# A fused GNN kernel: one small-statistics instruction for two tiles, and 20 instead of 8 dense groups inside the third convolution

## The chip, the cores and the metric

The kernel runs on one core of one Trainium2 chip. The metric is device time in microseconds (us) of one execution, the median of several. Five engines run their own instruction streams and meet at semaphores: PE (TensorE, the matmuls), DVE (VectorE), ACT (ScalarE), POOL (GpSimd) and SP (SyncE). Here SP issues the plain DMAs and POOL the indirect ones (gathers and scatters by row number).

## The reference

```python
# x: 50000 x 128 f32;  src, dst: 12500 edges, sorted by dst
def gin(x):                     # first layer, with a residual and a layer norm
    m = relu(concat(x[src], x[dst]) @ W_edge + b_edge)
    neigh = segment_sum(m, dst)
    return relu(((1 + eps) * x + neigh) @ W1 + b1) @ W2 + b2
x = layernorm(x + gin(x))
def graph_conv(f, W, b):
    h = (f * clip(deg_out, 1) ** -0.5) @ W
    return segment_sum(h[src], dst) * clip(deg_in, 1) ** -0.5 + b
y = relu(graph_conv(x, C1, c1)); y = relu(graph_conv(y, C2, c2)); y = relu(graph_conv(y, C3, c3))
out = layernorm(x + y)
```

A row that is nobody's `dst` has an empty sum: its output needs only its own row of `x` and constants. Everything is float32.

## The kernel before, in words

There are two kinds of work. A **tile** is 128 edges, and there are 98 (T). The tiles pass through four phases: `edge` (gather `x[src]` and `x[dst]`, the message matmul, the segment sum as a matmul with the 0/1 matrix `same`, the two-layer network, the residual, the first layer norm, store to `y_dram`), `conv1` and `conv2` (gather, segment-sum matmul "A", weight matmul "B", relu, store to `u_dram`), and `conv3`, which ends in the second layer norm and then has its rows scattered to `out` by POOL. A **dense group** is 384 rows of `x` treated as if they had no edges, and there are 131 (GROUPS), covering all 50000 rows. The scatter later overwrites the rows that have edges, so scatter number n may go only when the dense groups that hold its rows are in `out`.

The order on every engine is written out beforehand by step numbers. Each phase has T steps, a few drain steps and a gap. The tables `EDGE`, `CONV`, `CONV3` and `DENSE` say at which offset from its start a tile or a group has each stage; `steps` walks the step list and emits, per step, the stages with the largest offset first, then the dense stages, then (a second pass) the stages in `SECOND`. One tile starts per step. A dense group starts at a step in `dense_starts()`: every second step in the drains and gaps, `BETWEEN[phase]` of them spread over the 98 body steps of conv1 (26), conv2 (26) and conv3 (8), and what is left of the 131, one per two steps, behind the body of conv3: "the tail". In it only dense groups run on PE, DVE and ACT, beside POOL's scatters.

A dense group is: T (three transposes on PE, L368), T_out (ACT, L395), H (a matmul 128x384, L374), H_out (ACT, L400), O (six matmuls, L384 and L386), stats and aggregate (DVE, L422 and L427), square root (ACT, L404), reciprocal, dcov, y, dvar (DVE, L431 to L444), second root (ACT, L408), second reciprocal (DVE, L448), norm (ACT, L414), store (SP, L461).

A conv3 tile is: load of `yd` (SP, L655), A (PE, L582), A_out (DVE, L601, needs the A_out of the tile before it), B (PE, L591 and L592, needs A_out), add (DVE, L608), bn_stats (DVE, L612), bn_aggr (DVE, L615), square root `sd` (ACT, L639), reciprocal `rsd` (DVE, L618), `shift` (DVE, L621), norm (ACT, L644). An edge tile ends the same way: root (ACT, L524), reciprocal and shift (DVE, L561 and L564), norm (ACT, L530), store (SP, L570).

In the queue of POOL stand first the gathers of all four phases (L793), 14 tiles ahead at most, then the 98 scatters (L819), four tiles to a question whether their dense groups have landed. SP counts a landed group only when it issues the store of the group two behind it (`BEHIND`). SP also waits in its queue for a group's norm before it issues its store.

Of the kernel before, what the change touches and what calls it, by code (L numbers as in the profile page):

```python
# [8 lines left out]
P = 128  # L9
# [17 lines left out]
TP = TAIL // TR  # L27
DC = D + 1

RING = 7  # L30
HOTS = 8
STORES = 4
YDS = 14
# [2 lines left out]

PHASES = ["edge", "conv1", "conv2", "conv3"]
EDGE = {"T": 0, "T_out": 0, "M": 1, "M_out": 1, "N": 2, "N_out": 2, "H": 3, "H_out": 3, "O": 4,
        "add": 4, "stats": 5, "var": 5, "sd": 6, "rsd": 7, "shift": 7, "norm": 8, "store": 8}
CONV = {"scale": 0, "A": 1, "A_out": 2, "B": 3, "relu": 4, "store": 4}  # L40
CONV3 = {"yd": 0, "A": 1, "A_out": 2, "B": 3, "add": 4, "stats": 5, "var": 5, "sd": 6, "rsd": 7, "shift": 7, "norm": 8}
TILE = {"edge": EDGE, "conv1": CONV, "conv2": CONV, "conv3": CONV3}
DENSE = {"T": 0, "T_out": 1, "H": 2, "H_out": 3, "O": 4, "stats1": 5, "var1": 5, "sd1": 6, "rsd1": 7, "y": 7,
         "sd2": 8, "rsd2": 9, "norm": 10, "store": 11}
# [3 lines left out]

DRAIN = {"edge": 10, "conv1": 5, "conv2": 5, "conv3": 14}
GAP = {"edge": 4, "conv1": 7, "conv2": 7, "conv3": 106}  # L50
BETWEEN = {"conv1": 26, "conv2": 26, "conv3": 8}
ALONE = 4
ASK = 4
ASKS = -(-T // ASK)
# [35 lines left out]
def build(nc, x, src, dst, W_edge, b_edge, W1, b1, W2, b2, eps, C1, c1, C2, c2, C3, c3, out):  # L90
# [3 lines left out]
    with ctx:  # L94
# [3 lines left out]
        def sb(name, shape, dt=f32, scope=ctx):  # L98
            return scope.enter_context(nc.sbuf_tensor(name, shape, dt))
# [72 lines left out]
        relu_cb = sb("relu_cb", [P, 3, D])  # L172

        gx = sb("gx", [P, BODY, 2, D])
        xT = sb("xT", [P, RING, 2 * P])
        msg = sb("msg", [P, 2, D])
        aggT = sb("aggT", [P, 2, P])
        hT = sb("hT", [P, 2, 2 * P])
# [290 lines left out]


        def edge_pe(pe, n, stg):
            b, c = n % 2, n % RING
            if stg == "T":
                pe.wait_ge(gat[n % BODY], gathered("edge", n))
                wait(pe, S("e_x_out"), n)
                nc.tensor.transpose(pX[:, 0:P], gx[:, n % BODY, 0, :], ident[:, :])
                nc.tensor.transpose(pX[:, P:2 * P], gx[:, n % BODY, 1, :], ident[:, :]).then_inc(S("e_x"), 1)
            if stg == "M":
                pe.wait_ge(S("e_x_out"), n + 1)
                wait(pe, S("e_m_out"), n)  # L480
# [17 lines left out]
            if stg == "O":  # L498
                pe.wait_ge(S("e_h_out"), n + 1)
                wait(pe, S("e_o_out"), n)  # L500
                nc.tensor.matmul(pO[:, 0:2 * D], ones96[:, :], bsplit[:, 1:3, :].rearrange("p a d -> p (a d)"),
                                 start=True, stop=False)
                for a in range(2):
                    last = nc.tensor.matmul(pO[:, a * D:(a + 1) * D], hT[:, b, a * P:(a + 1) * P], W2s[:, :],  # L504
                                            start=False, stop=(a == 1))
                last.then_inc(S("e_o"), 1)

        def edge_act(act, n, stg):
            b, c = n % 2, n % RING
            if stg == "T_out":  # L510
                act.wait_ge(S("e_x"), n + 1)
                wait(act, S("e_h"), n - (RING - 1))
                nc.scalar.copy(xT[:, c, :], pX[:, 0:2 * P]).then_inc(S("e_x_out"), 1)
            if stg == "M_out":
                act.wait_ge(S("e_m"), n + 1)
                wait(act, S("e_n"), n - 1)
                nc.scalar.activation(msg[:, b, :], pM[:, 0:D], ACT.Relu).then_inc(S("e_m_out"), 1)
            if stg == "H_out":
                act.wait_ge(S("e_h"), n + 1)
                wait(act, S("e_o"), n - 1)  # L520
                nc.scalar.activation(hT[:, b, :], pH[:, 0:2 * P], ACT.Relu, bias=b1c[:, 0:1]).then_inc(S("e_h_out"), 1)
            if stg == "sd":
                act.wait_ge(S("e_var"), n + 1)
                nc.scalar.activation(sd[:, c, :], mv[:, c, :, 1], ACT.Sqrt, bias=epsc[:, 0:1]).then_inc(S("e_sd"), 1)  # L524
            if stg == "norm":
                slot = n % STORES
                act.wait_ge(S("e_shift"), n + 1)
                wait(act, stored[slot], stored_before("edge", n))
                for a in range(2):
                    last = nc.scalar.activation(yo[:, slot, a, :], res[:, c, a, :], ACT.Identity,  # L530
                                                scale=rs[:, c, a:a + 1], bias=shift[:, c, a:a + 1])
                last.then_inc(S("e_y"), 1)

        def edge_dve(dve, n, stg):
            b, c = n % 2, n % RING
            if stg == "N_out":
                dve.wait_ge(S("e_n"), n + 1)
                wait(dve, S("e_n_out"), n)
                wait(dve, S("e_h"), n - 1)

                nc.vector.scalar_tensor_tensor(aggT[:, b, :], col(cont, n), aggT[:, 1 - b, P - 1:P],
                                               pS[:, 0:P], ALU.mult, ALU.add).then_inc(S("e_n_out"), 1)
# [11 lines left out]
            if stg == "var":  # L554
# [1 line left out]
                for a in range(2):  # L556
                    last = nc.vector.bn_aggr(mv[:, c, a, :], st[:, c, a, :])
                last.then_inc(S("e_var"), 1)
            if stg == "rsd":
                dve.wait_ge(S("e_sd"), n + 1)  # L560
                nc.vector.reciprocal(rs[:, c, :], sd[:, c, :]).then_inc(S("e_rs"), 1)  # L561
            if stg == "shift":
                dve.wait_ge(S("e_rs"), n + 1)
                nc.vector.scalar_tensor_tensor(shift[:, c, :], mv[:, c, :, 0], -1.0, rs[:, c, :], ALU.mult, ALU.mult  # L564
                                               ).then_inc(S("e_shift"), 1)

        def edge_sp(sp, n, stg):
# [26 lines left out]

        def conv_dve(dve, c, n, stg):
            b, m, r = n % 2, n + (c - 1) * T, n % RING
            if stg == "A_out":
                dve.wait_ge(S("c_a"), m + 1)
                wait(dve, S("c_b"), m - 1)
                wait(dve, S("c_a_out"), m)  # L600
                nc.vector.scalar_tensor_tensor(aggT[:, b, :], col(cont, n), aggT[:, 1 - b, P - 1:P],  # L601
                                               (pX, pS)[b][:, 0:P], ALU.mult, ALU.add).then_inc(S("c_a_out"), 1)
            if c == 3:
# [9 lines left out]
                if stg == "var":  # L613
                    dve.wait_ge(S("c3_st"), n + 1)
                    nc.vector.bn_aggr(mv[:, r, 0, :], st[:, r, 0, :]).then_inc(S("c3_var"), 1)  # L615
                if stg == "rsd":
                    dve.wait_ge(S("c3_sd"), n + 1)
                    nc.vector.reciprocal(rs[:, r, 0:1], sd[:, r, 0:1]).then_inc(S("c3_rs"), 1)  # L618
                if stg == "shift":
                    dve.wait_ge(S("c3_rs"), n + 1)  # L620
                    nc.vector.scalar_tensor_tensor(shift[:, r, 0:1], mv[:, r, 0, 0:1], -1.0, rs[:, r, 0:1],  # L621
                                                   ALU.mult, ALU.mult).then_inc(S("c3_shift"), 1)

        def conv_act(act, c, n, stg):
            b, m, r = n % 2, n + (c - 1) * T, n % RING
            if stg == "scale" and c == 1:
                if n == 0:
                    act.wait_ge(S("v_scale"), 1)
                nc.scalar.activation(col(same, n), col(same, n), ACT.Identity, scale=scale[:, n:n + 1]
                                     ).then_inc(S("c1_scaled"), 1)  # L630
# [530 lines left out]
```

## Time and profile before

| what | value |
|---|---|
| time, median of 3 runs | 920.97 us (920.08 to 923.85) |
| the profiled execution: its own time, its span | 922.15 us, 920.4 us |
| PE, DVE, ACT, POOL busy | 87%, 79%, 75%, 62% of the span |
| mean granted TensorE clock | 0.976 |
| edge phase; conv1; conv2 (first to last A_out or gather of the phase) | to about 330; 348.6 to 471.1; 491.5 to 607.9 us |
| conv3, first to last A_out | 628.3 to 741.2 us |
| the tail, one dense group after the other | about 744 to 895 us |
| chain that ended last, by engine | PE 68%, DVE 14%, ACT 5%, DMA 4%, issue 4% |

Times are on the span's own clock. An engine's busy share is a mean over phases that differ, so what the change is worth has to be read phase by phase. Instructions on DVE and ACT overlap in the records (one starts before the last has ended), so what an instruction costs its engine is the distance from start to start.

### The profile page before, as it was taken

To read this page: it belongs to the slowest core of one execution; us is meant where nothing else is said; L and a number is where in the kernel's file an instruction comes from. 1 tells how busy PE (TensorE), PEld (TensorE's weight loads), DVE (VectorE), ACT (ScalarE), POOL (GpSimd) and SP (SyncE) were. 2 spreads that over 40 slices of the span, in tenths; PEclk is the share of its full clock that TensorE was granted. 3 is DMA by queue.
4 is the path that set the end of the run, shared out by engine and by line. 5 is a ranking of instruction groups with operands and counts; after the bars stand their busy time and mean duration, and the time that the engine had idled before them with its cause. 6 is when DMAs were issued, how large, how long until landed. Compare 5 with 4: busy or idle time off the path is not lost.

```text
span 920.4 us, 24186 instructions
## 1 busy us (share of the span) xinstructions
PE 799.9 (87%) x6260; PEld 708.2 (77%) x6260; DVE 723.9 (79%) x4200; ACT 693.9 (75%) x2292; POOL 570.7 (62%) x605
## 2 busy tenths in 40 slices
PE   0699999999999879999998999998877788888880
PEld 0699989999999868888877899977666666666760
DVE  3799999999998877667767777768989877777770
ACT  0388889889889878888877667667767678888871
POOL 3777766666664027777727777727777777774132
PEclk9999999999999999999999999999999999999995
DMA  2535445454442236666655666656445445555431
GB/s 69 167 90 155 130 144 169 132 177 136 150 139 86 87 121 177 188 175 192 194 163 176 193 196 194 195 168 181 137 136 143 122 146 177 185 180 162 146 109 42
DMA packets 119528, 138.70 MB, mean 151 GB/s; under 512 B 21278, under 2 KB 107515, under 8 KB 119396
## 3 DMA queue, kind: packets, MB, share of 16 engines
q1 hardware_dynamic: 100580, 99.32, 34.4%
q0 software_dynamic: 18816, 37.85, 15.9%
q8 instruction: 55, 0.90, 0.4%
q14 instruction: 77, 0.63, 0.2%
HBM read 79.84 MB, written 57.97 MB: 150 GB/s over the span
## 4 chain that ended last, share of the span: by engine, by line
PE 68%; DVE 14%; ACT 5%; DMA 4%; issue 4%; POOL 2%; SPq 1%; ACTq 0%; DVEq 0%; POOLq 0%
PE bank L384 11%; PE bank L386 9%; PE bank L374 7%; PE bank L592 6%; PE bank L582 5%; PE bank L504 4%; PE bank L495 4%; PE bank L1113 4%; ACT dhT L400 3%; PE bank L482 2%; DVE zout L439 2%; DMA u_dram<-uo 2%; PE bank L496 2%; PE bank L489 2%; PE bank L483 2%
## 5 line engine op out<-in xcount | busy, mean ns | idle before, releaser
L793 POOL DMA_INDIRECT gx<-in_x,idx x196 | 194.2, 991 | 82.6 <-issue 42.2
L793 POOL DMA_INDIRECT gx<-u_dram,idx x196 | 184.9, 943 | 92.5 <-issue 44.9
L384 PE MATMUL bank<-Ix,drT 128*128 128x129 f32 (+1 forms) x784 | 160.5, 287 | 33.0 <-ACT dhT L400 18.3
L384 PEld LDWEIGHTS bank<-Ix,drT 128*128 128x128 f32 (+1 forms) x784 | 119.1, 192 | 50.7 <-ACT dhT L400 46.4
L422 DVE BATCH_NORM_STATS2 dst<-bank 128x6 f32<-128x128 f32 x392 | 90.6, 287 | 80.0 <-PE bank L386 78.0
L386 PE MATMUL bank<-W2x,dhT 128*128 128x129 f32 (+1 forms) x784 | 152.2, 276 | 0.0
L819 POOL DMA_INDIRECT out<-same,idx x98 | 96.3, 983 | 74.9 <-SPq L468 47.8
L793 POOL DMA_INDIRECT gx<-y_dram,idx x98 | 92.5, 944 | 76.0 <-DMA y_dram<-yo 46.4
L414 ACT ACTIVATE zout<-zout,drs 128x128 f32<-128x128 f32 x392 | 126.9, 388 | 0.0
L582 PE MATMUL bank<-same,gx 128*128 128x128 f32 x588 | 117.1, 283 | 5.8 <-DMA gx<-u_dram,idx 5.4
L601 DVE SCALAR_TENSOR_TENSOR aggT<-cont,aggT,bank 128x128 f32<-128x128 bf16 x294 | 99.2, 337 | 28.2 <-PE bank L582 21.9
L386 PEld LDWEIGHTS bank<-W2x,dhT 128*128 128x128 f32 (+1 forms) x784 | 119.5, 193 | 0.0
L400 ACT ACTIVATE dhT<-bank,b1d 128x384 f32<-128x384 f32 x131 | 75.2, 574 | 53.6 <-PE bank L374 52.7
L439 DVE SCALAR_TENSOR_TENSOR zout<-bank,drs,kc 128x128 f32<-128x128 f32 x392 | 112.6, 343 | 0.0
L374 PE MATMUL bank<-drT,W1e 128*128 128x384 f32 (+1 forms) x262 | 106.0, 486 | 0.0
L582 PEld LDWEIGHTS bank<-same,gx 128*128 128x128 f32 x588 | 91.9, 197 | 8.7 <-DMA gx<-u_dram,idx 7.9
L395 ACT ACTIVATE drT<-bank,b2c 128x384 f32<-128x384 f32 x131 | 75.0, 572 | 21.2 <-PE bank L368 20.9
L591 PE MATMUL bank<-bsplit,ones 96*128 96x128 bf16 x294 | 66.6, 226 | 22.7 <-DVE aggT L601 16.1
L530 ACT ACTIVATE yo<-res,shift,rs 128x128 f32<-128x128 f32 x196 | 85.3, 486 | 0.0
L635 ACT ACTIVATE uo<-bank 128x128 f32<-128x128 f32 x196 | 52.1, 268 | 22.4 <-PE bank L592 12.5
L368 PEld LDWEIGHTS bank<-ident,xin 128*128 128x128 f32 x392 | 49.3, 141 | 22.2 <-issue 13.1
L368 PE MATMUL bank<-ident,xin 128*128 128x128 f32 x392 | 64.1, 273 | 0.0
(219 smaller groups left out, 2178.1 us busy)
## 6 DMA issues: line engine op xcount, KB each, us to landing
xin<-in_x SPq DMA_DIRECT2D x130, 192.0 KB
out<-zout SPq DMA_DIRECT2D x130, 192.0 KB, 2.2
y_dram<-yo SPq DMA_DIRECT2D x98, 128.0 KB
u_dram<-uo SPq DMA_DIRECT2D x196, 64.0 KB
dst_bc<-ids_dram SPq DMA_DIRECT2D x7, 896.0 KB
yd<-y_dram SPq DMA_DIRECT2D x98, 64.0 KB
src_bc<-ids_dram SPq DMA_DIRECT2D x7, 686.0 KB
gx<-in_x,idx POOLq DMA_INDIRECT x196
```

Source lines behind the costliest of these rows:

```text
L368: last = nc.tensor.transpose(g.into[:, k * w:(k + 1) * w], xin[0:w, g.xs, k * D:(k + 1) * D], ident[0:w, 0:w])
L374: nc.tensor.matmul(g.mid[:, 0:r * w], W1e[:, :], drT[:, b, 0:r * w], start=True, stop=True).then_inc(S("d_h"), 1)
L384: nc.tensor.matmul(g.out[0:w, k * DC:(k + 1) * DC], drT[:, b, k * w:(k + 1) * w], Ix[:, :], start=True, stop=False)
L386: last = nc.tensor.matmul(g.out[0:w, k * DC:(k + 1) * DC], dhT[:, b, k * w:(k + 1) * w], W2x[:, :], start=False, stop=True)
L400: nc.scalar.activation(dhT[:, b, 0:r * w], g.mid[:, 0:r * w], ACT.Relu, bias=b1d[:, 0:1]).then_inc(S("d_h_out"), 1)
L414: last = nc.scalar.activation(row, row, ACT.Identity, scale=drs2[0:w, s, k:k + 1])
L422: last = nc.vector.bn_stats(dst1[0:w, s, k, :], g.out[0:w, k * DC:k * DC + D])
L439: last = nc.vector.scalar_tensor_tensor(zout[0:w, s, k * D:(k + 1) * D], g.out[0:w, k * DC:k * DC + D], drs[0:w, s, k:k + 1], kc[0:w, :], ...
L582: nc.tensor.matmul((pX, pS)[b][:, 0:P], gx[:, n % BODY, 0, :], col(same, n), start=True, stop=True).then_inc(S("c_a"), 1)
L601: nc.vector.scalar_tensor_tensor(aggT[:, b, :], col(cont, n), aggT[:, 1 - b, P - 1:P], (pX, pS)[b][:, 0:P], ALU.mult, ALU.add).then_inc(S( ...
L793: return nc.gpsimd.indirect_dma_start(to, None, table, bass.IndirectOffsetOnAxis(ap=idx[:, column, n:n + 1], axis=0))
L819: nc.gpsimd.indirect_dma_start(out, bass.IndirectOffsetOnAxis(ap=idx[:, O_I, n:n + 1], axis=0), col(same, n), None, bounds_check=N - 1, oo ...
```

## The change

Two things. First, in `edge` and `conv3` the square root, the reciprocal and the shift are emitted only at odd tiles and treat two tiles at once (a slice of two ring slots). For that the ring of the statistics has 8 slots, where it had 7, `xT` gets a ring of its own of 5 slots, and the norm (and the edge store) stands one step later, at offset 9. Second, `BETWEEN["conv3"]` is 20, where it was 8.

```diff
-RING = 7
+RING = 8
+XR = 5
-        "add": 4, "stats": 5, "var": 5, "sd": 6, "rsd": 7, "shift": 7, "norm": 8, "store": 8}
+        "add": 4, "stats": 5, "var": 5, "sd": 6, "rsd": 7, "shift": 7, "norm": 9, "store": 9}
-CONV3 = {"yd": 0, "A": 1, "A_out": 2, "B": 3, "add": 4, "stats": 5, "var": 5, "sd": 6, "rsd": 7, "shift": 7, "norm": 8}
+CONV3 = {"yd": 0, "A": 1, "A_out": 2, "B": 3, "add": 4, "stats": 5, "var": 5, "sd": 6, "rsd": 7, "shift": 7, "norm": 9}
-BETWEEN = {"conv1": 26, "conv2": 26, "conv3": 8}
+BETWEEN = {"conv1": 26, "conv2": 26, "conv3": 20}
...
-        xT = sb("xT", [P, RING, 2 * P])
+        xT = sb("xT", [P, XR, 2 * P])
...
-                wait(act, S("e_h"), n - (RING - 1))
-                nc.scalar.copy(xT[:, c, :], pX[:, 0:2 * P]).then_inc(S("e_x_out"), 1)
+                wait(act, S("e_h"), n - (XR - 1))
+                nc.scalar.copy(xT[:, n % XR, :], pX[:, 0:2 * P]).then_inc(S("e_x_out"), 1)
...
+            pair = slice(r - 1, r + 1)
...
-                if stg == "rsd":
-                    dve.wait_ge(S("c3_sd"), n + 1)
-                    nc.vector.reciprocal(rs[:, r, 0:1], sd[:, r, 0:1]).then_inc(S("c3_rs"), 1)
-                if stg == "shift":
-                    dve.wait_ge(S("c3_rs"), n + 1)
-                    nc.vector.scalar_tensor_tensor(shift[:, r, 0:1], mv[:, r, 0, 0:1], -1.0, rs[:, r, 0:1],
+                if stg == "rsd" and n % 2 == 1:
+                    dve.wait_ge(S("c3_sd"), n // 2 + 1)
+                    nc.vector.reciprocal(rs[:, pair, 0], sd[:, pair, 0]).then_inc(S("c3_rs"), 1)
+                if stg == "shift" and n % 2 == 1:
+                    dve.wait_ge(S("c3_rs"), n // 2 + 1)
+                    nc.vector.scalar_tensor_tensor(shift[:, pair, 0], mv[:, pair, 0, 0], -1.0, rs[:, pair, 0],
                                                    ALU.mult, ALU.mult).then_inc(S("c3_shift"), 1)
...
-                if stg == "sd":
+                if stg == "sd" and n % 2 == 1:
                     act.wait_ge(S("c3_var"), n + 1)
-                    nc.scalar.activation(sd[:, r, 0:1], mv[:, r, 0, 1:2], ACT.Sqrt, bias=epsc[:, 0:1]
+                    nc.scalar.activation(sd[:, pair, 0], mv[:, pair, 0, 1], ACT.Sqrt, bias=epsc[:, 0:1]
                                          ).then_inc(S("c3_sd"), 1)
                 if stg == "norm":
-                    act.wait_ge(S("c3_shift"), n + 1)
+                    act.wait_ge(S("c3_shift"), n // 2 + 1)
```

The edge phase is edited in the same way. How the instructions then stand on DVE in the body of conv3: first before, in a stretch without a dense group, three steps (lines as in the kernel before).

```order
L601 SCALAR_TENSOR_TENSOR aggT<-cont,aggT,bank2 128x128
L621 SCALAR_TENSOR_TENSOR shift<-mv,rs 128x1
L615 BN_AGGR mv<-st 128x2
L618 RECIPROCAL rs<-sd 128x1
L612 BN_STATS st<-res 128x6
L608 SCALAR_TENSOR_TENSOR res<-bank1,yd 128x128
L601 SCALAR_TENSOR_TENSOR aggT<-cont,aggT,bank0 128x128
L621 SCALAR_TENSOR_TENSOR shift<-mv,rs 128x1
L615 BN_AGGR mv<-st 128x2
L618 RECIPROCAL rs<-sd 128x1
L612 BN_STATS st<-res 128x6
L608 SCALAR_TENSOR_TENSOR res<-bank3,yd 128x128
```

The changed kernel on DVE in the same body (its lines are 1 to 5 higher: L606 is A_out, L626 shift, L620 bn_aggr, L623 reciprocal, L423 and L428 the statistics of a dense group).

```order
L606 SCALAR_TENSOR_TENSOR aggT<-cont,aggT,bank0 128x128
L449 RECIPROCAL drs2<-dsd2 128x3
L626 SCALAR_TENSOR_TENSOR shift<-mv,rs 128x2
L620 BN_AGGR mv<-st 128x2
L617 BN_STATS st<-res 128x6
L613 SCALAR_TENSOR_TENSOR res<-bank3,yd 128x128
L606 SCALAR_TENSOR_TENSOR aggT<-cont,aggT,bank2 128x128
L423 BN_STATS dst1<-bank7 128x6 x3
L620 BN_AGGR mv<-st 128x2
L428 BN_AGGR dmv<-dst1 128x2 x3
L623 RECIPROCAL rs<-sd 128x2
L617 BN_STATS st<-res 128x6
```

A step has lost either its shift or its reciprocal, and the stages of a dense group come back every five steps, where it was every twelve. The groups in the body start at steps 11, 23, 35, 47, 60, 72, 84, 96 before, and at 3, 8, 13, 18, 23, 28, 33, 38, 43, 47, 52, 57, 62, 67, 72, 77, 82, 87, 92, 96 now.

On PE in the body of conv3, before: the last matmul of one group's O (L386) and the steps behind it, which hold tiles alone (L591 and L592 are B, L582 is A).

```order
L386 MATMUL bank4<-W2x,dhT 128x129
L591 MATMUL bank3<-bsplit,ones96 128x128
L592 MATMUL bank3<-C3s,aggT 128x128
L582 MATMUL bank2<-same,gx 128x128
L591 MATMUL bank1<-bsplit,ones96 128x128
L592 MATMUL bank1<-C3s,aggT 128x128
L582 MATMUL bank0<-same,gx 128x128
L591 MATMUL bank3<-bsplit,ones96 128x128
```

The changed kernel at such a place (L387 ends an O, L595 and L596 are B, L586 is A, L369 the transposes of the next group):

```order
L387 MATMUL bank7<-W2x,dhT 128x129
L595 MATMUL bank1<-bsplit,ones96 128x128
L596 MATMUL bank1<-C3s,aggT 128x128
L586 MATMUL bank0<-same,gx 128x128
L369 MATMUL bank5<-ident,xin 128x128 x3
L595 MATMUL bank3<-bsplit,ones96 128x128
L596 MATMUL bank3<-C3s,aggT 128x128
L586 MATMUL bank2<-same,gx 128x128
```

The transposes of the next group now follow one step behind the O of the group before, so at any step of the body one or two groups are on their way.

On ACT at the end of the edge phase, before (L530 is the last tile's norm):

```order
L395 ACTIVATE drT<-bank5,b2c 128x384
L530 ACTIVATE yo<-res,shift,rs 128x128 x2
L408 ACTIVATE dsd2<-dvar,epsk 128x3
L404 ACTIVATE dsd<-dmv,epsc 128x3
L400 ACTIVATE dhT<-bank6,b1d 128x384
```

and in the changed kernel (L532 is that norm):

```order
L396 ACTIVATE drT<-bank5,b2c 128x384
L409 ACTIVATE dsd2<-dvar,epsk 128x3
L405 ACTIVATE dsd<-dmv,epsc 128x3
L532 ACTIVATE yo<-res,shift,rs 128x128 x2
L401 ACTIVATE dhT<-bank6,b1d 128x384
```

The last edge norm stands behind two square roots of dense groups that stood behind it.

## Rows read from the trace of the kernel before

**Rows 1.** Stretch, length, busy PE, PEld, DVE, ACT, POOL, PEclk, DMA share, GB/s
```profile
47.00:140.00 93.00, 89.87 (x802) 85.60 (x801) 92.43 (x549) 80.32 (x285) 67.72 (x70) 1.00 0.45 130
140.00:288.00 148.00, 148.00 (x1388) 144.34 (x1387) 138.36 (x817) 132.83 (x459) 99.02 (x100) 1.00 0.48 146
...
493.20:608.80 115.60, 114.33 (x917) 102.85 (x915) 85.48 (x436) 80.72 (x279) 80.86 (x86) 1.00 0.68 196
...
631.60:743.80 112.20, 88.86 (x614) 74.37 (x615) 99.29 (x676) 80.88 (x253) 84.97 (x90) 0.94 0.51 146
```

**Rows 2.** The chain that ended last, two groups of the tail (start, us, what)
```profile
885.30 0.66 PE bank L374 x2
...
885.98 0.59 ACT dhT L400
...
888.22 0.66 PE bank L374 x2
```

**Rows 3.** POOL in order of time: first scatter, a wait, the last six
```profile
738.79 1.02 POOL L819 DMA_INDIRECT out<-same,idx  x1 [0.30 <-ACT same L644]
...
842.90 0.98 POOL L819 DMA_INDIRECT out<-same,idx  x1 [6.54 <-SPq L468]
...
902.28 0.98 POOL L819 DMA_INDIRECT out<-same,idx  x1 [7.78 <-SPq L468]
...
908.72 0.98 POOL L819 DMA_INDIRECT out<-same,idx  x1 [0.30 <-issue]
```

**Rows 4.** DVE in order of time, one bare step of conv3
```profile
652.66 0.34 DVE L601 SCALAR_TENSOR_TENSOR aggT<-cont,aggT,bank 128x128 f32<-128x128 bf16 x1
652.92 0.15 DVE L621 SCALAR_TENSOR_TENSOR shift<-mv,rs 128x1 f32<-128x1 f32 x1
652.99 0.17 DVE L615 BATCH_NORM_AGGREGATE mv<-st 128x2 f32<-128x6 f32 x1
653.08 0.13 DVE L618 RECIPROCAL rs<-sd 128x1 f32<-128x1 f32 x1
653.13 0.28 DVE L612 BATCH_NORM_STATS2 st<-res 128x6 f32<-128x128 f32 x1
...
653.51 0.34 DVE L601 SCALAR_TENSOR_TENSOR aggT<-cont,aggT,bank 128x128 f32<-128x128 bf16 x1
```

**Rows 5.** DVE in order of time, steps of conv3 with a dense group
```profile
641.36 0.33 DVE L601 SCALAR_TENSOR_TENSOR aggT<-cont,aggT,bank 128x128 f32<-128x128 bf16 x1
...
643.93 0.69 DVE L422 BATCH_NORM_STATS2 dst<-bank 128x6 f32<-128x128 f32 x3 [0.48 <-PE bank L386]
...
646.16 0.34 DVE L601 SCALAR_TENSOR_TENSOR aggT<-cont,aggT,bank 128x128 f32<-128x128 bf16 x1
...
647.99 0.34 DVE L601 SCALAR_TENSOR_TENSOR aggT<-cont,aggT,bank 128x128 f32<-128x128 bf16 x1
```

**Rows 6.** Who waited for whom, 628 to 744 us: total, times, longest
```profile
PEld bank L591 <- DVE aggT L601: 26.0, 42, 1.4
...
PEld bank L582 <- DMA gx<-u_dram,idx: 7.9, 11, 2.0
```

**Rows 7.** The conv3 tile's add (L608) and what it waited for
```profile
L608 DVE SCALAR_TENSOR_TENSOR res<-bank,yd x98: 258/273/292, 631.6 to 743.8; 128x128 f32<-128x128 f32 x98
...
  PE bank L592: 1.1, 3
```

**Rows 8.** PE waits in the edge phase, 47 to 140 us
```profile
PE bank L501 <- DVE res L546: 3.1, 5, 1.1
```

**Rows 9.** The turn from edge to conv1: ACT, POOL, and PE's A
```profile
335.30 0.87 ACT L530 ACTIVATE yo<-res,shift,rs 128x128 f32<-128x128 f32 x2
...
336.26 0.29 ACT L404 ACTIVATE dsd<-dmv,epsc 128x3 f32<-128x3 f32 x1
...
338.96 0.95 POOL L793 DMA_INDIRECT gx<-y_dram,idx  x1 [46.44 <-DMA y_dram<-yo]
...
L582 PEld LDWEIGHTS bank<-same,gx x588: 186/192/334, 347.0 to 740.8; 128*128 128x128 f32 x196
```

More of the change, by code:

```diff
@@ L471, in edge_pe @@
         def edge_pe(pe, n, stg):
-            b, c = n % 2, n % RING
+            b, c = n % 2, n % XR
             if stg == "T":
@@ L509, in edge_act @@
             b, c = n % 2, n % RING
+            pair = slice(c - 1, c + 1)
             if stg == "T_out":
                 act.wait_ge(S("e_x"), n + 1)
-                wait(act, S("e_h"), n - (RING - 1))
-                nc.scalar.copy(xT[:, c, :], pX[:, 0:2 * P]).then_inc(S("e_x_out"), 1)
+                wait(act, S("e_h"), n - (XR - 1))
+                nc.scalar.copy(xT[:, n % XR, :], pX[:, 0:2 * P]).then_inc(S("e_x_out"), 1)
             if stg == "M_out":
@@ L521, in edge_act @@
                 nc.scalar.activation(hT[:, b, :], pH[:, 0:2 * P], ACT.Relu, bias=b1c[:, 0:1]).then_inc(S("e_h_out"), 1)
-            if stg == "sd":
+            if stg == "sd" and n % 2 == 1:
                 act.wait_ge(S("e_var"), n + 1)
-                nc.scalar.activation(sd[:, c, :], mv[:, c, :, 1], ACT.Sqrt, bias=epsc[:, 0:1]).then_inc(S("e_sd"), 1)
+                nc.scalar.activation(sd[:, pair, :], mv[:, pair, :, 1], ACT.Sqrt, bias=epsc[:, 0:1]).then_inc(S("e_sd"), 1)
             if stg == "norm":
                 slot = n % STORES
-                act.wait_ge(S("e_shift"), n + 1)
+                act.wait_ge(S("e_shift"), n // 2 + 1)
                 wait(act, stored[slot], stored_before("edge", n))
@@ L535, in edge_dve @@
             b, c = n % 2, n % RING
+            pair = slice(c - 1, c + 1)
             if stg == "N_out":
@@ L558, in edge_dve @@
                 last.then_inc(S("e_var"), 1)
-            if stg == "rsd":
-                dve.wait_ge(S("e_sd"), n + 1)
-                nc.vector.reciprocal(rs[:, c, :], sd[:, c, :]).then_inc(S("e_rs"), 1)
-            if stg == "shift":
-                dve.wait_ge(S("e_rs"), n + 1)
-                nc.vector.scalar_tensor_tensor(shift[:, c, :], mv[:, c, :, 0], -1.0, rs[:, c, :], ALU.mult, ALU.mult
+            if stg == "rsd" and n % 2 == 1:
+                dve.wait_ge(S("e_sd"), n // 2 + 1)
+                nc.vector.reciprocal(rs[:, pair, :], sd[:, pair, :]).then_inc(S("e_rs"), 1)
+            if stg == "shift" and n % 2 == 1:
+                dve.wait_ge(S("e_rs"), n // 2 + 1)
+                nc.vector.scalar_tensor_tensor(shift[:, pair, :], mv[:, pair, :, 0], -1.0, rs[:, pair, :],
+                                               ALU.mult, ALU.mult
                                                ).then_inc(S("e_shift"), 1)
@@ L615, in conv_dve @@
                     nc.vector.bn_aggr(mv[:, r, 0, :], st[:, r, 0, :]).then_inc(S("c3_var"), 1)
-                if stg == "rsd":
-                    dve.wait_ge(S("c3_sd"), n + 1)
-                    nc.vector.reciprocal(rs[:, r, 0:1], sd[:, r, 0:1]).then_inc(S("c3_rs"), 1)
-                if stg == "shift":
-                    dve.wait_ge(S("c3_rs"), n + 1)
-                    nc.vector.scalar_tensor_tensor(shift[:, r, 0:1], mv[:, r, 0, 0:1], -1.0, rs[:, r, 0:1],
+                if stg == "rsd" and n % 2 == 1:
+                    dve.wait_ge(S("c3_sd"), n // 2 + 1)
+                    nc.vector.reciprocal(rs[:, pair, 0], sd[:, pair, 0]).then_inc(S("c3_rs"), 1)
+                if stg == "shift" and n % 2 == 1:
+                    dve.wait_ge(S("c3_rs"), n // 2 + 1)
+                    nc.vector.scalar_tensor_tensor(shift[:, pair, 0], mv[:, pair, 0, 0], -1.0, rs[:, pair, 0],
                                                    ALU.mult, ALU.mult).then_inc(S("c3_shift"), 1)
@@ L625, in conv_act @@
             b, m, r = n % 2, n + (c - 1) * T, n % RING
+            pair = slice(r - 1, r + 1)
             if stg == "scale" and c == 1:
@@ L636, in conv_act @@
             if c == 3:
-                if stg == "sd":
+                if stg == "sd" and n % 2 == 1:
                     act.wait_ge(S("c3_var"), n + 1)
-                    nc.scalar.activation(sd[:, r, 0:1], mv[:, r, 0, 1:2], ACT.Sqrt, bias=epsc[:, 0:1]
+                    nc.scalar.activation(sd[:, pair, 0], mv[:, pair, 0, 1], ACT.Sqrt, bias=epsc[:, 0:1]
                                          ).then_inc(S("c3_sd"), 1)
                 if stg == "norm":
-                    act.wait_ge(S("c3_shift"), n + 1)
+                    act.wait_ge(S("c3_shift"), n // 2 + 1)
                     nc.scalar.activation(col(same, n), res[:, r, 0, :], ACT.Identity, scale=rs[:, r, 0:1],
```

## The prediction

> **What bounds the kernel now.** I read the busy time by phase first, because the mean over the span mixes phases with different limits. In the body of conv2, with 26 dense groups in it, PE is busy for 114.33 of 115.60 us; in the body of conv3, with 8, for 88.86 of 112.20 us [rows 1]. So PE has holes in conv3, and the 12 groups that the change moves there come out of the tail, where nothing but dense groups runs. The second view is the chain that ended last, in the tail. There one group follows the other at 888.22 - 885.30 = 2.92 us, and the chain goes through PE's H (0.66), ACT's H_out (0.59) and back to PE's O [rows 2]. The tail is a loop of PE and ACT latency with nothing else in it, so each group taken out shortens it by 2.92 us.
>
> Third, what stands behind the tail. POOL's scatters start at 738.79 us and run at (908.72 - 902.28) / 5 = 1.29 us each; late in the tail they wait for landed groups, first at 842.90 us, and the last six start at 902.28 us, when the last groups are in [rows 3]. The end of the kernel is therefore the end of the dense groups plus six scatters and their landing, and it moves with the tail.
>
> Last, what bounds the body of conv3. DVE is busy for 99.29 of 112.20 us [rows 1], and PE waited 26.0 us in total for A_out, which DVE writes, against 7.9 us for gathered rows [rows 6]. A bare step takes DVE 653.51 - 652.66 = 0.85 us from one A_out to the next, without a hole [rows 4]. DVE sets the pace where gathers don't.
>
> **The tail.** Twelve groups leave it: 12 x 2.92 = **-35.1 us**. The tail's own rhythm is not touched (same stages, same banks: the first group that has more banks is number 93 where it was 81, which is the same in the alternation of two and of four).
>
> **The body of conv3 gets longer.** I take it from the first add to the last, 631.6 to 743.8 us, 112.2 us for 97 steps [rows 7]. Two prices:
> - A bare step, 0.85 us [rows 4].
> - A group. From the A_out at 641.36 to the group's bn_stats at 643.93 are 2.57 us, from there to the A_out at 647.99, behind the three y, 4.06 us [rows 5]. That is 6.63 us for five steps, against 5 x 0.85 = 4.25: a group costs the body 2.38 us. 0.48 of this is no work: DVE waits for PE's O to end [rows 5].
>
> With them, before: 97 x 0.85 = 82.5; seven groups wholly inside, 16.7; gather waits 7.9 [rows 6]; together 107.1. The 5.1 us that are left to 112.2 belong to groups of conv2's gap that reach into the first steps, to the eighth group, and to steps in which PE's H made DVE wait.
>
> After: 97 x 0.85 = 82.5, and 19 x 2.38 = 45.2 for the groups that start at steps 3 to 92 (that of step 96 ends outside). Of the 5.1 I keep 4, since with a group every five steps H falls on the step in which DVE does y and is hidden there. No gather wait is left: the body then needs some 1.3 us for a step, more than the gathers, which now make it wait for only 7.9 us in all at 112.2 / 97 = 1.16 us for a step.
>
> **The pairing.** In a bare step the shift takes 652.99 - 652.92 = 0.07 us of DVE and the reciprocal 653.13 - 653.08 = 0.05 [rows 4]; their durations (0.15 and 0.13) overlap with the next instruction. One of each is dropped per two tiles. The trace of before has no instruction of the shape with two strided columns. At best it costs what the one with one column does, so 49 x 0.12 = 5.9 us are saved; at worst a column more costs as much as an instruction more, and nothing is saved. The instruction is nearly all fixed time at this size, so I stay at the best price. In two of five steps DVE waits for PE's O anyway, so that a shorter step only lengthens the wait; I count three of five, **3.5 us**. On ACT the root of every second tile goes too; ACT is busy for 80.88 of 112.20 us [rows 1] and nobody in the sum waits for it.
>
> Body after: 82.5 + 45.2 + 4 - 3.5 = 128.2 us, **+16.0 us** on 112.2.
>
> The Trainium skill says otherwise of the price (page "VectorE: DVE Perf Modes", section "The DRAIN you can't avoid"): the next DVE instruction does not start until the pipeline of the last is empty. By that a dropped pair would give back both whole durations, 0.28 us, so 49 x 0.28 = 13.7 us, and the time would be 10 us lower. The rows speak against it, since bn_aggr starts 0.07 us after a shift that lasts 0.15.
>
> **The edge phase.** The same 0.12 us per pair of tiles. From 140 to 288 us PE is busy for all of 148 us [rows 1], and a faster DVE gives nothing. Before it, 47 to 140 us, DVE is busy for 92.43 of 93.00 us but PE for 89.87 as well [rows 1], and PE waited for DVE's add for 3.1 us in total [rows 8]. The gain lies between 0 and those 3.1 us; the pairing takes about 0.06 us off each of some 34 steps, 2 us, and part of it falls where PE doesn't wait. I take **-1.0 us**. The xT ring of 5 asks for the H of five tiles ago, which on PE stands ahead of the transposes that T_out waits for anyway: nothing.
>
> **The norm one step later.** At the end of edge the last norm now stands behind two roots of dense groups: it started at 335.30, it would start behind the root at 336.26, some 1.2 us later [rows 9]. Its store, and the first gather of conv1 behind that (338.96), move by as much. PE's first A of conv1 is at 347.0 us, 8 us after that gather was started [rows 9]; the delay is hidden in it, cost 0. If that cover were gone it would cost 1.2 us. In conv3 the norm feeds only the scatters, of which the first starts at 738.79 us [rows 3], some 100 us behind the norm of its tile: 0. The ring waits move with the ring: 8 slots for a norm at offset 9 leave the same three steps as 7 for offset 8.
>
> **Queues.** SP issues the yd loads of conv3, and a dense group's store stands between them and waits for its norm; there are 20 such places now. In the trace no add waited for yd: the only wait is 1.1 us, for PE [rows 7]. Cost 0, priced below.
>
> **Sum.** -35.1 + 16.0 - 1.0 = -20.1 us. The profiled execution took 922.15 us, its span 920.4; it becomes 902.0 with a span of 900.3. The median is 1.2 us under that execution, 920.97, so I predict **901 us**. A measurement of this kernel tells 0.5%, 4.6 us, from no change.
>
> **Rivals.**
> - *A group in the body costs only its work on DVE*, 2.38 - 0.48 = 1.90 us, and the pairing gives all of its 5.9. For it: with one or two groups always on their way, PE and DVE can fill each other's holes. Against: O follows A in PE's order, whatever the spacing. Body 82.5 + 36.1 + 4 - 5.9 = 116.7, +4.5; time 889.4 us. The gathers do not stop it: the last A was at 740.8 [rows 9].
> - *A group costs in the body what it costs in the tail*, 2.92 us, because a step with O, one with y and one with both T and bn_stats leave nothing to overlap. For it: the 26.0 us that PE waited for A_out with just 8 groups [rows 6]. Body 82.5 + 55.5 + 4 - 3.5 = 138.5, +26.3; time 911.2 us.
> - *The drain rule holds*: 13.7 in place of 3.5 us, time 891 us. Little speaks for it [rows 4].
> - *The scatters become the end* and the shorter tail is not seen. They need 92 x 1.29 = 118.7 us from 738.8, so the last six could start at 857.5 us at the earliest; the dense groups end at about 902 - 20 = 882. Even the cheapest case (870.7) leaves them waiting for groups. I give it nothing of its own.
> - *Slower: yd loads come late.* SP holds the yd of the next steps back until a group's norm is done; behind it they have four steps, 5.2 us, to land before the add. If they landed later, every group would stall DVE. The change is a loss by more than 0.5% when each of the 20 groups stalls the body by (20.1 + 4.6) / 20 = 1.2 us. At 1.5 us each the time would be 901 + 30 = 931 us. Against it: 98 adds, none of which waited for yd [rows 7].
>
> **How the numbers follow.** My forecast, body 123 to 134 us, time 896 to 906: 0.50. The dearer group, 906 to 916: 0.22. The cheaper one with the drain rule, 885 to 896: 0.20 (0.03 of it the rule). Within 0.5% of before, 916 to 926: 0.04, half the yd stall. Slower: 0.04. The range leaves 2 in 10 out: it reaches to just past the two bounds of a group's price, 889.4 and 911.2, so 888 to 912. Faster 0.92, same 0.04, slower 0.04.
>
> **What would show it.** In the profile after: the tail still at 2.92 us per group, 40 of them; first to last add of conv3 near 128 us, with DVE busy for almost all of it; no wait of PE for gathered rows there; five steps with a group near 6.5 us; the first scatter near 739 us and the last six still starting behind a wait for SP, near 882 us; no wait of the add for yd; in edge, PE's wait for the add down from 3.1 us; the shift and the reciprocal over two columns still near 0.15 us. I am wrong if a group's five steps take much other than 6.5 us (that is the largest unknown: 0.5 us on it is 10 us in the end), if the tail changes its rhythm, or if SP's queue appears in the waits.

## The result and the profile after

The changed kernel takes 898.71 us (median of 4 runs, 895.37 to 901.16) against 922.41 us for the kernel before; the ratio is 0.9741, 95% interval 0.9704 to 0.9777. The forecast was 901 us, worked out from 920.97 us for the kernel before (the median of its first three runs): -20.1 us forecast, -23.7 us measured. A second series of five runs gave 897.91 against 921.73 us, ratio 0.9741 (0.9716 to 0.9766).

The profiled execution took 895.37 us, span 893.6 us. First the busy time in the body of conv3, from its first add to its last, in the changed kernel, with the columns of [rows 1].

```profile
627.00:751.80 124.80, 105.38 (x812) 90.82 (x813) 114.55 (x736) 94.95 (x284) 94.62 (x100) 1.00 0.58 168
```

The body takes 124.8 us, where it took 112.2: +12.6. DVE is still its fullest engine, and PE has gone from 88.86 to 105.38 us of work in it. The granted clock there is 1.00, the level of 2.4 GHz, where it was 0.94 [rows 1]. The body also starts 631.6 - 627.0 = 4.6 us earlier in this profiled execution.

DVE in order of time, from just ahead of one group's bn_stats to the next one's (L606 is A_out, L423 a group's bn_stats):

```profile
660.16 0.34 DVE L606 SCALAR_TENSOR_TENSOR aggT<-cont,aggT,bank 128x128 f32<-128x128 bf16 x1
660.42 0.17 DVE L432 RECIPROCAL drs<-dsd 128x3 f32<-128x3 f32 x1
660.50 0.13 DVE L626 SCALAR_TENSOR_TENSOR shift<-mv,rs 128x2 f32<-128x2 f32 x1
660.55 0.17 DVE L620 BATCH_NORM_AGGREGATE mv<-st 128x2 f32<-128x6 f32 x1
...
661.94 0.34 DVE L606 SCALAR_TENSOR_TENSOR aggT<-cont,aggT,bank 128x128 f32<-128x128 bf16 x1
662.19 0.17 DVE L620 BATCH_NORM_AGGREGATE mv<-st 128x2 f32<-128x6 f32 x1
662.28 0.13 DVE L623 RECIPROCAL rs<-sd 128x2 f32<-128x2 f32 x1
662.33 0.27 DVE L617 BATCH_NORM_STATS2 st<-res 128x6 f32<-128x128 f32 x1
...
664.44 0.69 DVE L423 BATCH_NORM_STATS2 dst<-bank 128x6 f32<-128x128 f32 x3 [0.54 <-PE bank L387]
...
670.94 0.69 DVE L423 BATCH_NORM_STATS2 dst<-bank 128x6 f32<-128x128 f32 x3 [0.54 <-PE bank L387]
```

From one group's bn_stats to the next are 670.94 - 664.44 = 6.50 us; the rounds alternate, and the seven from the A_out at 637.66 to the one at 682.95 us take 6.47 us on average. The forecast was 6.45. The wait for O has grown from 0.48 [rows 5] to 0.54 us. The two-column reciprocal starts 0.09 us behind bn_aggr and lets the next instruction start 0.05 us later, as the one-column form did [rows 4].

What the add waited for, and the last scatters:

```profile
L613 DVE SCALAR_TENSOR_TENSOR res<-bank,yd x98: 255/272/277, 627.0 to 751.8; 128x128 f32<-128x128 f32 x98
its engine sat idle before it (us, times) until:
who waited for it (us, times):
```

```profile
862.85 0.98 POOL L825 DMA_INDIRECT out<-same,idx  x1 [9.76 <-SPq L469]
...
875.48 0.98 POOL L825 DMA_INDIRECT out<-same,idx  x1 [7.78 <-SPq L469]
...
881.91 0.98 POOL L825 DMA_INDIRECT out<-same,idx  x1 [0.31 <-issue]
```

No add waits for anything. The last six scatters still wait 7.78 us for landed groups, the same wait as before, 26.8 us earlier than in [rows 3].

The chain through the tail of the changed kernel, to be held against [rows 2]:

```profile
858.49 0.66 PE bank L375 x2
...
859.17 0.59 ACT dhT L401
...
861.41 0.66 PE bank L375 x2
```

2.92 us for a group, unchanged. From the last add to the end of the span the profiled executions took 920.4 - 743.8 = 176.6 us before and 893.6 - 751.8 = 141.8 after: -34.8 us for the 12 groups, forecast -35.1. So the two profiled executions differ by -4.6 ahead of the body, +12.6 in it and -34.8 behind it, -26.8 us; the medians differ by 3.1 us less.

### The profile page after: what moved, and what is told of

Its sections match the earlier page's. It is cut to its first block, busy times and chain, and to the rows that moved or that the text cites. A ratio compares the mean times of both kernels' runs of the same rounds, so it can differ in the third digit from the quotient of the medians.

```text
span 893.6 us, 23893 instructions
## 1 busy us (share of the span) xinstructions
PE 783.3 (88%) x6260; PEld 699.2 (78%) x6260; DVE 707.9 (79%) x4004; ACT 674.5 (75%) x2194; POOL 570.1 (64%) x605
## 4 chain that ended last, share of the span: by engine, by line
PE 64%; DVE 22%; ACT 5%; issue 4%; DMA 2%; SPq 1%; POOL 1%; ACTq 0%; DVEq 0%; POOLq 0%
PE bank L385 11%; PE bank L387 10%; PE bank L375 7%; PE bank L596 6%; PE bank L586 5%; PE bank L1119 4%; PE bank L505 3%; PE bank L496 3%; DVE zout L440 3%; DVE dst L423 3%; ACT dhT L401 3%; PE bank L483 2%; PE bank L369 2%; PE bank L595 2%; PE bank L490 2%
## 5 line engine op out<-in xcount | busy, mean ns | idle before, releaser
L385 PE MATMUL bank<-Ix,drT 128*128 128x129 f32 (+1 forms) x784 | 159.1, 285 | 28.8 <-ACT dhT L401 14.2
L385 PEld LDWEIGHTS bank<-Ix,drT 128*128 128x128 f32 (+1 forms) x784 | 118.6, 191 | 44.1 <-ACT dhT L401 39.7
L423 DVE BATCH_NORM_STATS2 dst<-bank 128x6 f32<-128x128 f32 x392 | 90.5, 286 | 78.0 <-PE bank L387 76.6
L387 PE MATMUL bank<-W2x,dhT 128*128 128x129 f32 (+1 forms) x784 | 152.0, 276 | 0.0
L387 PEld LDWEIGHTS bank<-W2x,dhT 128*128 128x128 f32 (+1 forms) x784 | 119.3, 192 | 0.0
L606 DVE SCALAR_TENSOR_TENSOR aggT<-cont,aggT,bank 128x128 f32<-128x128 bf16 x294 | 98.9, 336 | 21.0 <-PE bank L586 14.8
L586 PE MATMUL bank<-same,gx 128*128 128x128 f32 x588 | 113.2, 275 | 0.0
L440 DVE SCALAR_TENSOR_TENSOR zout<-bank,drs,kc 128x128 f32<-128x128 f32 x392 | 112.5, 342 | 0.0
L586 PEld LDWEIGHTS bank<-same,gx 128*128 128x128 f32 x588 | 89.3, 192 | 0.8
L532 ACT ACTIVATE yo<-res,shift,rs 128x128 f32<-128x128 f32 x196 | 85.1, 486 | 0.0
L595 PE MATMUL bank<-bsplit,ones 96*128 96x128 bf16 x294 | 65.5, 223 | 22.1 <-DVE aggT L606 19.4
L369 PE MATMUL bank<-ident,xin 128*128 128x128 f32 x392 | 64.5, 274 | 0.0
L369 PEld LDWEIGHTS bank<-ident,xin 128*128 128x128 f32 x392 | 49.1, 142 | 18.8 <-issue 11.4
```

Of the source, the lines that this page charges most:

```text
L369: last = nc.tensor.transpose(g.into[:, k * w:(k + 1) * w], xin[0:w, g.xs, k * D:(k + 1) * D], ident[0:w, 0:w])
L385: nc.tensor.matmul(g.out[0:w, k * DC:(k + 1) * DC], drT[:, b, k * w:(k + 1) * w], Ix[:, :], start=True, stop=False)
L387: last = nc.tensor.matmul(g.out[0:w, k * DC:(k + 1) * DC], dhT[:, b, k * w:(k + 1) * w], W2x[:, :], start=False, stop=True)
L423: last = nc.vector.bn_stats(dst1[0:w, s, k, :], g.out[0:w, k * DC:k * DC + D])
L440: last = nc.vector.scalar_tensor_tensor(zout[0:w, s, k * D:(k + 1) * D], g.out[0:w, k * DC:k * DC + D], drs[0:w, s, k:k + 1], kc[0:w, :], ...
L586: nc.tensor.matmul((pX, pS)[b][:, 0:P], gx[:, n % BODY, 0, :], col(same, n), start=True, stop=True).then_inc(S("c_a"), 1)
```

## The experiments

Every ratio is to the kernel before, run beside on the same chip. "Body" is first to last add of conv3 in the profiled execution. The first two runs take the two parts of the change by themselves, and the next three go after the price of a group.

**e1: the denser body alone.** Edit on the kernel before:

```diff
-BETWEEN = {"conv1": 26, "conv2": 26, "conv3": 8}
+BETWEEN = {"conv1": 26, "conv2": 26, "conv3": 20}
```

> Only the table entry, 20 dense groups in the body of conv3; roots, reciprocals and shifts one per tile as before. My theory (DVE sets the body's pace; a dropped pair of small instructions is worth 0.12 us in three of five steps): the body, first to last add, 3 to 6 us longer than in the changed kernel (124.8 us), so 128 to 131 us, and the edge phase 1 to 2 us longer; ratio to before 0.977 to 0.982. Rival, the whole gain comes from the move alone: the same time as the changed kernel within 0.2%, ratio 0.974. Rival, the drain rule (0.28 us per pair): body 138 us, ratio 0.988.

Measured: 902.60 us, ratio 0.9782 (0.9766 to 0.9798), body 759.3 - 631.4 = 127.9 us. The body is 3.1 us longer than with the pairing, where I had 3.5 in the sum and expected 128 to 131 us here. Moving the groups is worth some 20 us by itself (922.26 to 902.60). The drain rule's 138 us is 10 us off: it falls. The busy time in this body, to be held against the line of the changed kernel above:

```profile
631.40:759.30 127.90, 106.06 (x817) 91.48 (x818) 119.58 (x832) 106.58 (x334) 96.75 (x102) 1.00 0.56 167
```

The pairing takes 119.58 - 114.55 = 5.0 us of work off DVE. Of these, 2.1 us come back as waiting: DVE waits for O for 7.0 us in this body and for 9.1 us in that of the changed kernel.

**e2: the pairing alone.** Edit on the changed kernel:

```diff
-BETWEEN = {"conv1": 26, "conv2": 26, "conv3": 20}
+BETWEEN = {"conv1": 26, "conv2": 26, "conv3": 8}
```

> Only the pairing, with 8 dense groups in the body as before. My theory: edge gains 1 to 2 us; the body of conv3 is half held by gathers, so the shorter step is mostly turned into waiting for gathered rows: body 110 to 112 us (112.2 before); ratio 0.996 to 0.999. The waits for gathered rows go up from 7.9 us. If half-clock stretches of PE cost the body something before, they should be there again (granted clock about 0.94 in the body). Rival, the pairing is worth its price everywhere: body 106 us, ratio 0.991.

Measured: 919.78 us against 922.26, ratio 0.9979 (0.9965 to 0.9994), body 740.7 - 628.6 = 112.1 us. The body is as long as before, 112.2, although DVE has less to do in it. PE's waits from 625 to 742 us in this kernel (total, times, longest):

```profile
PEld bank L586 <- DMA gx<-u_dram,idx: 13.8, 21, 1.3
...
PE bank L586 <- DMA gx<-u_dram,idx: 9.6, 17, 1.1
```

The wait of weight loads for gathered rows has gone from 7.9 [rows 6] to 13.8 us: with 8 groups POOL's gathers catch what DVE gains. So the 0.2% that this kernel wins come from ahead of conv3's body, whose first add is at 628.6 us where it was at 631.6. Taken as the edge term they are about 2 us, interval 0.6 to 3.2. The clock went to half in two stretches of 3.4 us within this body, and in none of the bodies with 20 or more groups.

**e3: 26 groups.** Edit on the changed kernel:

```diff
-BETWEEN = {"conv1": 26, "conv2": 26, "conv3": 20}
+BETWEEN = {"conv1": 26, "conv2": 26, "conv3": 26}
```

> The changed kernel with 26 groups in the body of conv3. If a group costs the body about 2.4 us and the tail 2.92 whatever the spacing, six more are worth 6 x 0.5 = 3 us less than the changed kernel: ratio to before 0.970 to 0.972, body about 139 us. Rival, a group every 3.8 steps lets O, y and the transposes fall on each other: a group costs 2.9 us or more, body 142 us or more, no gain or a loss, ratio 0.974 or above.

Measured: 879.41 us, ratio 0.9531 (0.9513 to 0.9550), body 754.0 - 629.7 = 124.3 us. Both expectations fall. Six more groups cost the body nothing, so all of their 6 x 2.92 = 17.5 us in the tail are won. The busy time in this body (DVE is the third number with an x behind it), then DVE in it in order of time:

```profile
629.70:754.00 124.30, 121.50 (x918) 102.53 (x918) 124.30 (x814) 107.94 (x324) 94.13 (x100) 1.00 0.63 187
```

```profile
684.54 0.34 DVE L606 SCALAR_TENSOR_TENSOR aggT<-cont,aggT,bank 128x128 f32<-128x128 bf16 x1
...
685.08 0.86 DVE L440 SCALAR_TENSOR_TENSOR zout<-bank,drs,kc 128x128 f32<-128x128 f32 x3
...
686.38 0.34 DVE L606 SCALAR_TENSOR_TENSOR aggT<-cont,aggT,bank 128x128 f32<-128x128 bf16 x1
...
687.50 0.67 DVE L423 BATCH_NORM_STATS2 dst<-bank 128x6 f32<-128x128 f32 x3
...
689.65 0.34 DVE L606 SCALAR_TENSOR_TENSOR aggT<-cont,aggT,bank 128x128 f32<-128x128 bf16 x1
```

The bn_stats of the group (L423) no longer waits for O. Four steps take 689.65 - 684.54 = 5.11 us. A bare step is 0.79 us here, the mean of one with the shift and one with the reciprocal, so a group costs 5.11 - 4 x 0.79 = 1.95 us, DVE's work and nothing else: DVE is busy for all of the 124.30 us. The y of the group before (L440, 0.86 us) now stands in the step ahead of O, and while DVE is in it, PE gets through its matmuls. First PE in the changed kernel (L595 is the start of B, L385 that of O), then O in this one:

```profile
662.33 0.23 PE L595 MATMUL bank<-bsplit,ones 96*128 96x128 bf16 x1 [0.61 <-DVE aggT L606]
...
662.90 0.39 PE L385 MATMUL bank<-Ix,drT 128*128 128x129 f32 x2
```

```profile
685.71 0.49 PE L385 MATMUL bank<-Ix,drT 128*128 128x129 f32 x2
```

In the changed kernel PE first waits 0.61 us for the A_out behind y (at 661.94 us) and starts O 0.96 us after that A_out began. Here O starts while y still runs, 0.67 us ahead of the next A_out, and it is done when DVE comes to bn_stats.

**e4: the wait for O taken away at the old spacing.** Edit on the changed kernel, in short:

```diff
+LATE = {k: v + (v >= 5) for k, v in DENSE.items()}
+def offsets(start):
+    q, t = step_list()[start]
+    return LATE if q == "conv3" and t < T else DENSE
...
-                        for stg, off in DENSE.items():
+                        for stg, off in OFFS[m].items():
```

> The changed kernel, but for dense groups that start in the body of conv3 every stage from the first bn_stats on stands one step later. It takes away DVE's wait for the end of O (0.54 us, 20 times) without touching anything else. If DVE alone sets the body's pace, the body is 8 to 10 us shorter (115 to 117 us) and the ratio to before 0.963 to 0.966. Rival, PE sets it at that place (A_out, B, A, O in a row, and DVE waits for A in place of O): the wait moves to A_out and the body stays within 3 us of 124.8, ratio 0.971 to 0.974.

Measured: 887.90 us, ratio 0.9623 (0.9607 to 0.9640), body 744.3 - 629.6 = 114.7 us. As my theory had it, and a little more. DVE's wait for O (total, times, longest) was

```profile
DVE dst L423 <- PE bank L387: 10.6, 20, 0.6
```

in the changed kernel and is

```profile
DVE dst L433 <- PE bank L397: 0.6, 1, 0.6
```

here. These totals reach from 628 us to just behind the body. Inside the two bodies alone the wait is 9.1 us (17 times) and 0, and the body is 10.1 us shorter.

**e5: 20 groups, but four steps apart.** Edit on the changed kernel:

```diff
         if q == "edge":
             new = t >= T and t % 2 == 0
         elif t >= T:
             new = t % 2 == 0
+        elif q == "conv3":
+            new = t % 4 == 3 and t < 80
```

> The changed kernel, again 20 groups in the body of conv3, but every four steps (3, 7, ... 79) and none behind step 79. My theory now: the price of a group hangs on its distance to the next. At five steps DVE reaches bn_stats before PE's O ends and waits 0.54 us; at four the y of the group before stands ahead of it, holds DVE up for as long, and the wait is gone: 1.9 us for a group in place of 2.4. Body 113 to 117 us (124.8 in the changed kernel), ratio to before 0.961 to 0.966, like the run with the stages one step later. Rival: the 26 groups were cheap for their number or by chance, and 20 groups cost the body what they did: body 123 us or more, ratio 0.972 or above.

Measured: 886.58 us, ratio 0.9629 (0.9602 to 0.9656), body 744.1 - 627.8 = 116.3 us. The number of groups is that of the changed kernel and only their places differ, so the distance it is:

```profile
627.80:744.10 116.30, 108.84 (x818) 92.73 (x819) 115.47 (x751) 94.63 (x292) 88.24 (x93) 1.00 0.62 183
```

DVE is busy for 115.47 of the 116.3 us and never waits for O in this body. This settles why the expectations of e3 missed.

**e6: 26 groups without the pairing.** Edit on the kernel before:

```diff
-BETWEEN = {"conv1": 26, "conv2": 26, "conv3": 8}
+BETWEEN = {"conv1": 26, "conv2": 26, "conv3": 26}
```

> The kernel before with 26 groups in the body, without the pairing. At five steps a part of the pairing was lost in DVE's wait for O (3.1 of 5.9 us came through). At four steps there is no such wait, so all of the 5.9 us should be missing here: body 129.5 to 131 us against 124.3 with the pairing, ratio 0.959 to 0.962. Rival, the pairing is worth 3 us at any spacing: body 127.5 us, ratio 0.956 to 0.957.

Measured: 886.71 us, ratio 0.9616 (0.9592 to 0.9639), body 762.9 - 633.8 = 129.1 us. The pairing shortens this body by 4.8 us, against 3.1 us at five steps. It lies between the two expectations, nearer to 5.9 than to 3.

```profile
633.80:762.90 129.10, 123.56 (x920) 102.72 (x919) 128.75 (x909) 116.73 (x373) 97.21 (x103) 1.00 0.62 181
```

DVE is busy for nearly all of this body and for all of e3's, so there was no wait in which a saving could be lost. What is missing to 5.9 us is in the price: 4.8 / 49 = 0.10 us for a pair, where I had 0.12.

**e7: 30 groups.** Edit on the changed kernel: `"conv3": 30`.

> The changed kernel with 30 groups in the body. If DVE's own work stays the price (1.9 us against 2.92 in the tail), the dense groups end 4 us earlier than with 26; but with 26 the scatters waited only 5.7 us in all and the last six started at 859.55 us, while they can't start before about 736.9 + 92 x 1.29 = 855.6. So at most 4 us: ratio 0.948 to 0.950 if both hold. Rival, at 3.3 steps PE and the banks of the groups bind (PE was busy 121.5 of 124.3 us with 26): a group costs more than in the tail and the time is that of 26 groups or above, ratio 0.953 or more.

Measured: 878.32 us, ratio 0.9531 (0.9507 to 0.9555), body 760.8 - 629.0 = 131.8 us. The four groups cost 7.5 us, 1.9 each, as said, so DVE's work stays the price; but the time is that of 26 groups, and the expected ratio of 0.948 to 0.950 is missed. ACT's last work on a dense group, in this kernel:

```profile
851.78 1.55 ACT L415 ACTIVATE zout<-zout,drs 128x128 f32<-128x128 f32 x5
```

and POOL near its end:

```profile
855.50 0.99 POOL L825 DMA_INDIRECT out<-same,idx  x1 [0.30 <-issue]
856.80 0.98 POOL L825 DMA_INDIRECT out<-same,idx  x1 [0.30 <-issue]
...
864.54 0.98 POOL L825 DMA_INDIRECT out<-same,idx  x1 [0.30 <-issue]
```

The dense groups are done before POOL has come to its last scatters, and no wait of it is longer than 0.3 us: 98 scatters of 1.29 us behind the last gather are the end now. That queue also starts later here, its first scatter at 739.40 us where it was at 736.87 in e3, behind the last gather. The rival of the prediction in which the scatters become the end, worth nothing there, holds at 30 groups. At 26 it does not yet: in e3 the last six started at 859.55 us behind a wait of 4.5 us for dense groups.

**a1: the changed kernel again.** No edit.

> The changed kernel once more, beside the others of this call. All theories: ratio 0.973 to 0.976; body of conv3 near 124.8 us without a half-clock stretch. It tells how much of the 1.9 and 1.0 us by which conv1 and conv2 were shorter in the first profile stays: if they come from the change, both are there again; if they are what differs from one execution to the next (waits for the u_dram stores), they scatter.

Measured: 897.91 us, ratio 0.9741 (0.9716 to 0.9766), body 757.1 - 632.1 = 125.0 us, without a half-clock stretch. Conv1, first to last A_out, took 122.5 us in the profile before, 120.6 in the first profile after and 123.6 here; it scatters, so the first profile's shorter conv1 is not put down to the change.

**The best of them.** 26 groups (e3, 879.41 us) and 30 (e7, 878.32 us) are level, and both beat the changed kernel by some 2%, 19 us.

## Why the prediction was right, and where it was off

**The tail.** -35.1 us forecast (12 x 2.92 is 35.0), -34.8 us measured. Right, with the rhythm of 2.92 us kept.

**A group's price at this spacing.** 6.45 us for five steps forecast, 6.47 measured on average. Right. But the reason that I gave against the cheaper group, "O follows A in PE's order, whatever the spacing", was wrong: at four steps the wait for O is gone (e3, e5) and a group costs 1.95 us. The rival's price of 1.90 us was real, and one step of distance away.

**The remainder of 4 us.** This is the step that missed: the prediction kept 4 of the 5.1 us of the old body that it could not place. Without the pairing the sum of bare steps and groups is 82.5 + 45.2 = 127.7 us, and e1 measured 127.9: the remainder is 0.2 us net. The body was forecast at 128.2 and came out at 124.8, and that is nearly all of what separates -20.1 from -23.7 us.

Two parts of the old remainder can be placed in the trace of before. The first is a wait for ACT that the prediction did not see. A dense group's norm (L414) holds ACT for 0.97 us, the root of a tile (L639) stands behind it, and the tile's reciprocal on DVE (L618) starts late:

```profile
662.93 0.33 DVE L601 SCALAR_TENSOR_TENSOR aggT<-cont,aggT,bank 128x128 f32<-128x128 bf16 x1
663.20 0.97 ACT L414 ACTIVATE zout<-zout,drs 128x128 f32<-128x128 f32 x3
664.07 0.28 ACT L639 ACTIVATE sd<-mv,epsc 128x1 f32<-128x1 f32 x1
664.38 0.16 DVE L618 RECIPROCAL rs<-sd 128x1 f32<-128x1 f32 x1
664.85 0.34 DVE L601 SCALAR_TENSOR_TENSOR aggT<-cont,aggT,bank 128x128 f32<-128x128 bf16 x1
```

These two steps take 664.85 - 662.93 = 1.92 us in place of 1.70. Such a pair of steps stands eight times in that body, some 1.8 us in all, so the prediction's "nobody in the sum waits for it", said of ACT, does not hold there. At five steps the norm falls on the step in which DVE waits for O, and the five-step rounds of e1 have no such pair.

The second part goes with PE's clock. Its granted clock went to the half level, 1.2 GHz, for 3.4 us four times in that body. Just ahead PE had stood idle, three times for 1.1 us until A_out and once for 1.84 us until gathered rows came. Two of the four, with the clock in the third column from the end:

```profile
634.00:639.00 5.00, 4.37 (x25) 4.17 (x26) 4.92 (x33) 4.51 (x16) 3.78 (x5) 0.66 0.68 204
...
682.00:687.00 5.00, 5.00 (x31) 4.69 (x29) 2.59 (x16) 2.10 (x6) 3.78 (x5) 0.66 0.72 207
```

In three of these stretches the pair of steps behind a norm took 2.04 to 2.06 us in place of 1.92, 0.4 us in sum. In the fourth O ran, and DVE waited for it for 1.84 us. At full clock, but also right behind a wait of PE for gathered rows (0.46 us one time, 1.05 us another), it waited for 0.99 us both times; the first of them is shown:

```profile
686.55 0.69 DVE L422 BATCH_NORM_STATS2 dst<-bank 128x6 f32<-128x128 f32 x3 [1.84 <-PE bank L386]
...
701.01 0.69 DVE L422 BATCH_NORM_STATS2 dst<-bank 128x6 f32<-128x128 f32 x3 [0.99 <-PE bank L386]
```

The usual wait was 0.48 us [rows 5], so the clock's part there is between 0.85 and 1.36 us, and 1.2 to 1.8 us for all four stretches. Both parts together are 3.0 to 3.6 of the 5.1 us. I had read the 0.94 of [rows 1] and priced nothing on it. No body with 20 or more groups has such a stretch (eight profiles: after, e1, e3 to e7, a1). That a denser body is what keeps the clock up fits them all; no run changed the clock by itself, so it is not shown.

**The pairing.** 3.5 us forecast in the body, 3.1 measured (e1 against the changed kernel). The argument for "three of five steps" holds: of 5.0 us of work less, 3.1 came through at five steps, and at four, where the wait for O is absent, 4.8 us did (e6). The price was too high: 0.10 us for a pair, where the prediction had 0.12. The 13.7 us that the prediction drew from the Trainium skill, page "VectorE: DVE Perf Modes", section "The DRAIN you can't avoid", are refuted by e1 and e6. The same section of the Trainium skill adds that a next instruction which is not held starts earlier, and that is what these traces show: starts 0.05 to 0.09 us apart, of instructions that last 0.13 to 0.17 us. The advice of the Trainium skill on the same page, section "Rules for kernel authors", to reduce the number of chained DVE instructions, agrees with both runs in its sign: 0.06 to 0.1 us for a pair dropped, by 3.1 and 4.8 us over 49.

**The edge.** -1.0 us forecast, about -2 us by e2 (0.6 to 3.2), if all that e2 wins is put down to it. The profiles leave the size open. From the first to the last add of `edge` the three kernels without the pairing took 289.3 to 289.6 us. With it, three profiles took 286.6 or 286.7 us and four took 289.3 to 289.7, and these four are the ones in which PE's granted clock between 44 and 52 us was 0.79, with a part of the time at the half level; in the other three it was 1.00. So the pairing gave 3 us or nothing in this phase. That the half-clock stretch takes the gain back fits these seven profiles, but no run tested it, and without the pairing the clock made no such difference (289.6 us at 0.79, 289.3 and 289.5 at 1.00). The first profile of the changed kernel is one of the three, which is a part of why its profiled execution won 26.8 us and the medians differ by 23.7.

**The norm one step later.** The last edge norm starts behind two roots, as forecast: ACT in the changed kernel

```profile
334.37 0.28 ACT L409 ACTIVATE dsd<-dvar,epsk 128x3 f32<-128x3 f32 x1
334.56 0.29 ACT L405 ACTIVATE dsd<-dmv,epsc 128x3 f32<-128x3 f32 x1
334.75 0.87 ACT L532 ACTIVATE yo<-res,shift,rs 128x128 f32<-128x128 f32 x2
```

and conv1's first gather at 338.26 us is still 7 us ahead of PE's first A, at 345.3 us. Cost 0, right.

**The queues.** No add waited for yd in any of the profiles after. The slower rival did not show.

## What to carry to other kernels

Before moving work from a serial tail into a body, read the body's steps one by one and split the price of a moved piece into work and wait: the work is paid wherever it stands, while the wait hangs on what stands next to it, and one step of distance turned it on or off here (0.54 us, 17 times in the body). A small saving on an engine comes through only in the steps in which that engine waits for nobody, so it should be multiplied by that share and no more (3.1 of 5.0 us here). And after each such move look for the queue that becomes the end: here it was POOL's scatters, at 30 groups.

## What the runs showed of the hardware that was not expected

A reciprocal or a product over two strided columns costs DVE what it costs over one: 0.131 and 0.143 us median against 0.130 and 0.15. And PE's half-clock stretches are not free even in a body that PE does not bound: with a group's O in one, DVE waited for 1.84 us, against 0.99 us at full clock behind late gathered rows and 0.48 us without them.
